# Last attention of a decoder: other units for the row maxima, values in one piece, shift rows in the ring of banks

### What does this kernel compute?

```python
qh = (q @ Wq + bq).reshape(B, LQ, HEADS, D_K).transpose(0, 2, 1, 3)     # 4 x 16 x 512 x 16
kh = (k @ Wk + bk).reshape(B, LKV, HEADS, D_K).transpose(0, 2, 1, 3)    # 4 x 16 x 1601 x 16
vh = (v @ Wv + bv).reshape(B, LKV, HEADS, D_K).transpose(0, 2, 1, 3)
scores = jnp.einsum('bhqd,bhkd->bhqk', qh, kh) * scale
attn = jax.nn.softmax(scores, axis=-1)
out = jnp.einsum('bhqk,bhkd->bhqd', attn, vh)
```

### What was edited?

In the last attention a unit now takes 512 keys instead of 401 or 398. The 65 keys that three such cuts leave over are taken for the four query tiles of a head together: four small products side by side in one bank and one reduction over 128x4x65. A group has 48 + 4 = 52 units in place of 64. A tile of keys has three turns instead of four, with the values product in one piece of 512 queries. The transposed shift rows take their place in the ring of three banks like a unit, four units into the next group's, and VectorE copies them out instead of ScalarE. The number of units done ahead, and the spreading of the first group's extra units, change too: they are spread over the first group instead of following its first scores. The causal attention, which shares the function, keeps its units and turns and gets the new way of the shift rows.

```diff
...
@@ -1566,29 +1566,34 @@
     q0 = lambda kt: kt * P if causal else 0
 
     CUTS = -(-NK // BANK)
-    KU = -(-NK // CUTS)
-    keys_of = lambda qt, e: (0, (qt + 1) * P) if causal else (e * KU, min((e + 1) * KU, NK))
-    units = [(h + j, qt, e) for h in range(0, G, 2) for qt in range(TB) for e in range(CUTS) for j in range(2)]
+    WHOLE, REST = divmod(NK, BANK)
+    if causal:
+        units = [(h + j, qt, 0) for h in range(0, G, 2) for qt in range(TB) for j in range(2)]
+    else:
+        units = [unit for h in range(0, G, 2)
+                 for unit in [(h + j, qt, e) for qt in range(TB) for e in range(WHOLE) for j in range(2)] +
+                 [(h + j, None, WHOLE) for j in range(2)]]
     U = len(units)
     R1 = 3
-    EARLY = U if causal else 26
-    LEAD = U if causal else 4
-    TURNS = 3 if causal else 4
+    EARLY = U if causal else 18
+    LEAD = U if causal else 5
+    TURNS = 3
     POINTS = TURNS * KT
-    M_POINT = 2 if causal else 34
-
-    def due(point):
-
-        return min(U, U * (point + 1) // POINTS + 1)
-
-    FIRST = due(M_POINT) - (U - EARLY)
-    assert 0 <= FIRST <= min(EARLY, U - R1) and (EARLY == U or due(M_POINT - 4) >= U - EARLY) and PAIRS % 2 == 0
-    ROUND = -(-(U + 1) // R1) * R1
-    KEPT = ROUND - U
-
-    def at(n):
-
-        return n + (n >= FIRST) * KEPT
+    BEHIND = 3 if causal else 4
+    LAST_POINT = POINTS * (U - EARLY) // U + 2
+    assert BEHIND < LEAD and EARLY >= LEAD
+
+    def due(point, count):
+
+        return min(count, count * (point + 1) // POINTS + 1)
+
+    def at(g, n):
+
+        return g * U + n + (max(g - 1, 0) + (n > BEHIND and g > 0))
+
+    def shift_at(g):
+
+        return at(g + 1, BEHIND) + 1 if g < GROUPS - 1 else at(g, U - 1) + 1
 
     COLS = G * TB
     VLOADS = 1 if NK % P == 0 else 2
@@ -1598,7 +1603,7 @@
         Vg = sb(name + "_V", [P, R, KT, G * VW], F32)
         PR = KT if causal else R
         Pr = sb(name + "_P", [P, PR, G, L], F32)
-        part = sb(name + "_part", [P, COLS, CUTS], F32)
+        part = sb(name + "_part", [P, 2, COLS, CUTS], F32)
         mx = sb(name + "_mx", [P, 2, COLS], F32)
         mh = sb(name + "_mh", [P, 2, 2, COLS // 2], BF16)
         mrow = sb(name + "_mrow", [2 * COLS, P], BF16)
...
@@ -1630,7 +1635,7 @@
             @block.sync
             def _(sp):
                 def maxima(g, u):
-                    sp.wait_ge(s_mrow, g + 1)
+                    sp.wait_ge(s_1free, shift_at(g) + 1)
                     for odd in range(2):
                         to = base(odd) + HALF
                         sp.dma_start(hb.q(u)[to:to + 2, 0:G // 2, :].rearrange("p h (t n) -> p (h t) n", n=P),
@@ -1699,40 +1704,37 @@
 
             @block.tensor
             def _(pe):
-                def bank_free(g, k):
-
-                    g_, k_ = (g, k - R1) if k >= R1 else (g - 1, k - R1 + ROUND)
-                    if (g_ < 0 or g == 0 and k_ < FIRST + KEPT and k_ >= FIRST):
-                        return
-                    if k_ == FIRST:
-                        pe.wait_ge(s_mrow, g_)
-                    elif k_ < FIRST:
-                        pe.wait_ge(s_1free, g_ * U + (k_ + 1))
-                    elif k_ < FIRST + KEPT:
-                        if g_ or FIRST:
-                            pe.wait_ge(s_1free, g_ * U + FIRST)
-                    else:
-                        pe.wait_ge(s_1free, g_ * U + (k_ - KEPT + 1))
+                def bank_free(place):
+
+                    if place >= R1:
+                        pe.wait_ge(s_1free, place - R1 + 1)
 
                 def unit(g, u, n, first):
 
                     if n == 0:
                         pe.wait_ge(hb.s_kq[u], 16 * hb.LOADS * (first + 1))
-                    bank_free(g, at(n))
+                    bank_free(at(g, n))
                     h, qt, e = units[n]
-                    k0, k1 = keys_of(qt, e)
-                    tile, to = base(h), place(h, 0)
-                    pe.matmul(slot(n)[:, 0:k1 - k0], hb.q(u)[tile:tile + HALF, to, qt * P:(qt + 1) * P],
-                              hb.k(u)[tile:tile + HALF, to, k0:k1], start=True, stop=True,
-                              tile_position=(tile, 0)).then_inc(s_1, 1)
-
-                def maxima(g):
-
+                    tile, to, out = base(h), place(h, 0), bank(at(g, n))
+                    if qt is None:
+                        for t in range(TB):
+                            last = pe.matmul(out[:, t * REST:(t + 1) * REST],
+                                             hb.q(u)[tile:tile + HALF, to, t * P:(t + 1) * P],
+                                             hb.k(u)[tile:tile + HALF, to, e * BANK:NK], start=True, stop=True,
+                                             tile_position=(tile, 0))
+                    else:
+                        width = (qt + 1) * P if causal else BANK
+                        last = pe.matmul(out[:, 0:width], hb.q(u)[tile:tile + HALF, to, qt * P:(qt + 1) * P],
+                                         hb.k(u)[tile:tile + HALF, to, e * BANK:e * BANK + width], start=True, stop=True,
+                                         tile_position=(tile, 0))
+                    last.then_inc(s_1, 1)
+
+                def shift(g):
+
+                    bank_free(shift_at(g))
                     pe.wait_ge(s_mh, g + 1)
-                    if g < GROUPS - 1:
-                        bank_free(g + 1, FIRST)
-                    pe.matmul(M_PS, mh[:, :, :, :].rearrange("p o e c -> p (o e c)"), env.identb,
-                              start=True, stop=True).then_inc(s_mt, 1)
+                    pe.matmul(M_PS(g), mh[:, :, :, :].rearrange("p o e c -> p (o e c)"), env.identb,
+                              start=True, stop=True).then_inc(s_1, 1)
 
                 def scores(g, u, kt, h, first):
                     p = (kt * G + h) // 2
@@ -1751,79 +1753,66 @@
                                              stop=(half == 1), tile_position=(tile, 0))
                     last.then_inc(s_2, 1)
 
-                def values(g, u, kt, first, part=0, parts=1):
+                def values(g, u, kt, first):
 
                     r = rows(kt)
-                    if kt == 0 and part == 0:
+                    if kt == 0:
                         pe.wait_ge(s_v[u], 16 * VLOADS * (first + 1))
                         pe.wait_ge(s_ot, g + 1)
-                    if part == 0 and causal:
+                    if causal:
                         pe.wait_ge(s_tri, g * KT + (kt + 1))
-                    elif part == 0:
+                    else:
                         pe.wait_ge(s_exp, g * PAIRS + (kt + 1) * (G // 2))
-                    c0, c1 = max(q0(kt), part * L // parts), (part + 1) * L // parts
                     for h in range(G):
-                        last = pe.matmul(O_PS[h * VW:(h + 1) * VW, c0:c1], Vg[0:r, u, kt, h * VW:(h + 1) * VW],
-                                         Pr[0:r, (u * KT + kt) % PR, h, c0 - q0(kt):c1 - q0(kt)],
-                                         start=(kt == 0 and part == 0), stop=(kt == KT - 1 and part == parts - 1),
-                                         skip_group_check=(parts > 1), tile_position=(0, h * VW))
-                    if part == parts - 1:
-                        last.then_inc(s_pv, 1)
+                        last = pe.matmul(O_PS[h * VW:(h + 1) * VW, q0(kt):L], Vg[0:r, u, kt, h * VW:(h + 1) * VW],
+                                         Pr[0:r, (u * KT + kt) % PR, h, 0:L - q0(kt)], start=(kt == 0), stop=(kt == KT - 1),
+                                         tile_position=(0, h * VW))
+                    last.then_inc(s_pv, 1)
 
                 def group(g, u, first, before, ahead):
 
                     after = [(1, n) for n in range(EARLY, U)] * (ahead >= 1) + [(2, n) for n in range(EARLY)] * (ahead >= 2)
+                    if not before:
+                        after = [(1, n) for n in range(LEAD, EARLY)] + after
                     done = 0
-                    late = 0
-                    if not before:
-                        after = [(1, n) for n in range(max(LEAD, FIRST), EARLY)] + after
-                        late = len(after) - U
-                    parts = TURNS - 2
                     for kt in range(KT):
                         for turn in range(TURNS):
                             point = kt * TURNS + turn
                             if turn == 0:
                                 scores(g, u, kt, 0, first)
-                            elif turn == TURNS - 2:
+                            elif turn == 1:
                                 scores(g, u, kt, 2, first)
-                            else:
-                                part = turn // 2 if parts == 2 else 0
-                                if kt >= 1:
-                                    values(g, u, kt - 1, first, part, parts)
-                                elif before:
-                                    values(g - 1, (u + R - 1) % R, KT - 1, None, part, parts)
```

(130 more changed lines are left out.)

### What did one profiled run look like?

One profiled execution on the slowest core, in us unless ns is written; L12 is line 12 of the kernel. 1 busy time (PEld: TensorE's weight loads), 2 busy tenths in 40 slices (PEclk: granted clock), 3 DMA queues, 4 the chain that ended last, 5 costly groups with the idle time before them and its releaser, 6 DMA issues. The chain is left out here.

```text
span 1700.3 us, 28460 instructions
## 1 busy us (share of the span) xinstructions
PE 1501.6 (88%) x11098; PEld 801.3 (47%) x11098; DVE 1098.6 (65%) x2514; ACT 771.0 (45%) x1030; POOL 333.6 (20%) x393
## 2 busy tenths in 40 slices
PE   6886789968999989669988599999999999999976
PEld 3454468854989876313336213333333333332455
DVE  4898135543122128668866498889898899894356
ACT  2443224421111102335663207777777777778531
POOL 3233300013000027633336300000000000000141
PEclk9987889979999989859999759999999999999998
DMA  9554400024788832953412811322223322220001
GB/s 350 177 163 148 134 1 1 1 81 170 260 288 295 284 119 84 297 187 109 117 33 73 241 36 36 82 60 59 59 62 87 85 60 59 59 60 1 1 1 50
DMA packets 149785, 190.01 MB, mean 112 GB/s; under 512 B 15723, under 2 KB 123775, under 8 KB 149522
## 3 DMA queue, kind: packets, MB, share of 16 engines
q1 hardware_dynamic: 136860, 154.84, 30.1%
q0 software_dynamic: 9200, 29.64, 5.6%
q10 hardware_dynamic: 3590, 3.70, 0.7%
HBM read 129.52 MB, written 58.34 MB: 110 GB/s over the span
## 5 line engine op out<-in xcount | busy, mean ns | idle before, releaser
L1863 DVE TENSOR_REDUCE xa_part<-psum 128x1 f32<-128x401 f32 (+1 forms) x1024 | 515.4, 567 | 69.5 <-PE psum L1725 69.3
L1834 ACT ACTIVATE xa_P<-psum 128x1024 f32<-128x1024 f32 (+1 forms) x416 | 425.9, 1024 | 154.7 <-PE psum L1749 150.9
L1725 PE MATMUL psum<-xa_K,sa_Q 48*128 48x401 bf16 (+1 forms) x1024 | 315.9, 351 | 21.2 <-PEq L1909 13.7
L1749 PE MATMUL psum<-sa_Q,xa_K 50*128 50x512 bf16 (+3 forms) x1664 | 303.8, 381 | 2.9 <-DMA sa_Q<-xa_mrow 2.9
L1766 PE MATMUL psum<-xa_P,xa_V 128*32 128x256 f32 (+1 forms) x3328 | 266.0, 391 | 4.1 <-issue 2.8
L1725 PEld LDWEIGHTS psum<-xa_K,sa_Q 48*128 48x128 bf16 x1024 | 90.0, 95 | 233.6 <-DVE xa_part L1863 201.9
L1766 PEld LDWEIGHTS psum<-xa_P,xa_V 128*32 128x32 f32 (+1 forms) x3328 | 66.1, 108 | 159.3 <-issue 89.0
L1860 DVE CUSTOM_DVE_ANT_0 psum<-psum,cf_sb 128x128 f32<-128x128 f32 (+3 forms) x256 | 118.1, 522 | 32.8 <-PE psum L1725 32.7
L1164 PEld LDWEIGHTS psum<-xtT,wgu 128*128 128x128 f32 x992 | 117.1, 194 | 5.8 <-issue 4.6
L1164 PE MATMUL psum<-xtT,wgu 128*128 128x128 f32 x992 | 117.5, 277 | 1.4 <-issue 0.8
L1666 POOL DMA_DIRECT2D xa_V<-vx x16 | 16.7, 1044 | 512.4 <-PE psum L1766 499.8
(11 more groups left out here) (230 smaller groups left out, 2137.8 us busy)
## 6 DMA issues: line engine op xcount, KB each, us to landing
wgu<-in_f_gu SPq DMA_DIRECT2D x31, 1024.0 KB
xa_K<-kx SPq DMA_DIRECT2D x192, 100.1 KB, 4.5
wdn<-in_f_dn SPq DMA_DIRECT2D x31, 512.0 KB
vx<-xv_v SPq DMA_DIRECT2D x48, 256.0 KB, 3.8
xa_V<-vx POOLq DMA_DIRECT2D x16, 768.0 KB, 6.6
sa_Q<-qs SPq DMA_DIRECT2D x64, 96.0 KB, 2.3
sa_K<-ks SPq DMA_DIRECT2D x64, 96.0 KB, 2.4
sa_Q<-qx SPq DMA_DIRECT2D x64, 96.0 KB, 2.3
```

What stands on the lines that cost most here:

```text
L1725: pe.matmul(slot(n)[:, 0:k1 - k0], hb.q(u)[tile:tile + HALF, to, qt * P:(qt + 1) * P], hb.k(u)[tile:tile + HALF, to, k0:k1], start=True, s ...
L1749: last = pe.matmul(out(j), hb.k(u)[tile:tile + depth, to, kt * P:kt * P + r], hb.q(u)[tile:tile + depth, to, q0(kt):L], start=(half == 0), ...
L1834: act.activation(Pr[0:r, (u * KT + kt) % PR, h:h + 2, 0:w_], S_PS(p)[0:r, :, 0:w_], ACT.Exp, scale=SCALE).then_inc(s_exp, 1)
L1863: dve.tensor_reduce(part[:, col, e:e + 1], slot(n)[:, 0:k1 - k0], AX, ALU.max).then_inc(s_1free, 1)
```

### How long did it take before?

| | before |
|---|---|
| time, median of 3 runs | 1705.9 us (1696.82 to 1707.89) |
| profiled execution | 1702.03 us, span 1700.3 us |
| granted TensorE clock, mean | 0.929 |
| busy in the span: PE / DVE / ACT | 1501.6 / 1098.6 / 771.0 us |
| L1863 row maxima, DVE | 515.4 us, x1024 |
| L1834 exp, ACT | 425.9 us, x416 |
| L1725 units, PE | 315.9 us, x1024 |
| L1749 scores, PE | 303.8 us, x1664 |
| L1766 values, PE | 266.0 us, x3328 |

### What was predicted before the run?

TensorE was taken to set the steady pace, with VectorE coming up close behind. Groups 42 us less, the start about 6 and about 1 us less: 1706 - 49 = 1657 us, range 1635 to 1682.

### Faster or slower?

The edit saved 4.4% of the run time.

The changed kernel takes 1629.71 us (median of 4, 1628.26 to 1633.99) against 1706.89 us for the kernel before in the same comparison: ratio 0.9562, 95% interval 0.9519 to 0.9605. The forecast of 1657 us, with 1635 as its lower end, gave too small a gain. The profiled execution took 1629.92 us, span 1628.2 us, 72.1 us under the span before.

A forecast was written before the change was run, and what follows sets the result against it.

The forecast's parts named there:

- each switch costs TensorE about 0.15 us: Last attention: filling and draining at each values/scores switch, about 0.15 us; one piece saves 3.9 us per group.
- VectorE comes up behind and the two engines can't both be full: Last attention, steady groups: TensorE and VectorE need about 32 us each; coupled by three banks, a group takes 33.2 us.
- The price of 0.60 us for 512 columns: VectorE in the last attention: one reduction of 512 columns takes about 0.60 us, 48 of them per group.
- The size of a group's fall: Last attention: a group falls from about 36 to 33.2 us, 2.9 us less, 42 us over about 14.5 groups.
- the causal loop stays within 2 us: Causal attention: the loop's time changes by no more than 2 us.
- The start: Last attention's start: spreading the 20-unit burst saves about 6 us; the first group's 64 units become about 1 us shorter.
- The strongest rival: Last attention: VectorE starves during 1 us of values; group 37.5 us, kernel 1720 us; slower by over 1% given 0.04.

### Why the forecast had the direction but too small a gain

**What caused the gain.** Of the 72.1 us between the two profiled spans, 53.0 lie in the steady and last groups of the last attention, whose group fell from 36.50 to 32.83 us. Two parts of the change make this together, the values product in one piece and the units of 512 keys, and neither does it alone. In us per group:

| | values in two pieces | values in one piece |
|---|---|---|
| 64 units of 401 keys | 36.47 | 36.15 |
| 52 units of 512 keys | 35.34 | 32.83 |

(The first cell also has the old way of the shift rows; with that and one piece a group took 36.36 us, so it counts for 0.2 us.)

One piece takes up to 3.94 us per group off TensorE's own need: a group took 35.34 us with two pieces, where TensorE was busy 99.35%, and 31.40 us with one, seen when VectorE reduced only half of each unit. Whether this shows in the time hangs on VectorE's supply. During the 1.0 us of a whole values product no unit comes. From the freeing of the last bank ahead of it to VectorE's start on the next unit 1.79 us pass with units of 401 keys and 1.88 us with units of 512 (read in the kernels with one piece and short units, and with two banks). What the filled banks hold for VectorE must cover this:

| values in one piece | banks hold, us | stretch, us | short by, us | tile of keys, us | VectorE's work in it, us | group, us |
|---|---|---|---|---|---|---|
| 401 keys, three banks | 3 x 0.483 = 1.45 | 1.79 | 0.34 | 2.76 | 5 x 0.483 = 2.42 | 36.15 |
| 512 keys, three banks | 3 x 0.60 = 1.80 | 1.88 | 0.08 | 2.49 | 4 x 0.60 = 2.40 | 32.83 |
| 512 keys, two banks | 2 x 0.60 = 1.20 | 1.88 | 0.68 | 3.08 | 4 x 0.60 = 2.40 | 39.96 |

In each row the tile of keys is longer than VectorE's work in it by what the banks are short, to 0.01 us. The stretches of the first and third row are read in those kernels themselves; only the second row, which takes over the 1.88 us, tests the rule. The trace lists the idle time as 0.08 us less (0.26 us in the first row, 0.60 us in the last, none in the second), as back to back one reduction is recorded until 0.08 us after the start of the next. So the changed kernel's ring covers the stretch almost, not fully.

**That each switch costs TensorE about 0.15 us: right in size, and in part luck.** The forecast took 0.15 us for each change between values and scores, 3.9 us per group, as an estimate without a sum behind it. The group of 35.34 us with two pieces and that of 31.40 us with one and halved reductions differ by 0.152 us for each of 26 switches; undisturbed tiles of keys alone, 2.66 and 2.40 us, give 0.13 us, and the rest is waiting in a few longer turns. The Trainium skill, TensorEngine Tiling (Array Packing), section Key Properties, says that changing the tiling mode drains TensorE. The values run in tiles of 128 rows by 32 columns and the scores and units in tiles of 64 rows by 128 columns, so every such change is one of mode; by that rule, the runs agree, with 0.13 to 0.15 us as the price here. Whether TensorE alone made the 36.47 us of the kernel before, at 97.7% busy, wasn't tried.

**That VectorE comes up behind and the two engines can't both be full: right.** The forecast had TensorE and VectorE at about 32 us each and a group at 33.2. A group takes 32.83 us, longer than either engine needs by itself. TensorE's own is 31.40 us. VectorE's own is about 30.8 us, an estimate: at the loop's start the 52 units of a group take it 30.35 us, from 961.70 to 992.05 in the changed kernel, and its four small steps on the maxima add about 0.5 us. The other 2 us are waits for units: 0.09 us at every tile of keys and three longer ones of 1.0 us together. Shorter reductions bring the group down to TensorE's 31.40 us, so it is the two engines with the ring between them, and not VectorE alone, that set the pace now. The price of 0.60 us for 512 columns held: at the loop's start 24 take 14.44 us. The Trainium skill, Vector Engine (DVE) Microarchitecture Reference, section Measured stream behaviour on trn2, gives 1.0417 ns per column and about 75 ns per instruction; an estimate by that page is 0.61 us for 512 columns and 0.49 for 401, and the runs agree, with 0.60 and 0.483.

**The size of a group's fall: wrong.** The forecast divided 100 us by a count of 78 ScalarE instructions, 28 per group, and took "about 36 us" for the kernel before; output copies lie 36.47 us apart. It arrived at 33.2 us, and 32.83 were measured. Between 36 and 33.2 lie 2.8 us, for which it wrote 2.9. It also left out what the units alone bring: with 512 keys and the values still in two pieces a group took 35.34 us, 1.1 us less. That may be the fewer changes to a unit and back, 52 for 64, but wasn't told apart from VectorE's shorter work and the new way of the shift rows. The fall was 3.67 us per group instead of 2.9, in all 53.0 us instead of 42. This is the larger of the two misses, by about 1 us.

**That the causal loop stays within 2 us: wrong.** It became 10.1 us shorter, a group 8.69 us in place of 9.32. The forecast gave no sum for this step; what moved from one engine to another there is a copy of about 0.27 us on either, and what it left out is the ring of three banks. In the kernel before, the shift row's bank was held until ScalarE had copied it, and the next place stayed empty; for that part of each group the units had two banks. With the old function for the causal loop alone the kernel took 1637.64 us and the causal group 9.32 us. With one empty place put back, and nothing else in this loop, it was 8.99 us: 0.31 of the 0.63 us. The other 0.32 us belongs to ScalarE's copy, to the order in which VectorE splits the maxima between units, or to the shift row's place, after the fourth unit in place of the fifth; these weren't told apart. Two of the fifteen steps of the kernel before took 10.7 us besides, and none in the changed kernel, which makes 2.8 of the 10.1 us; why is open.

**The start: right.** The first scores come 0.9 us earlier (forecast 1), and the first group is 5.4 us shorter (forecast 6).

**The strongest rival, that VectorE starves behind the whole product: the mechanism is real, at the other width.** It was priced, without a sum, at 37.5 us per group for the changed kernel, with the slower reductions of 512 columns as the reason. The longer reductions are what keeps the starving away: with units of 401 keys it holds the group at 36.15 us, and with 512 it costs 0.09 us per tile of keys.

The sum: 49 us were forecast; 11 us are missing in the groups, 10 in the causal loop, 0.7 us too many at the start, and about 3 us lie in parts that the change doesn't touch. The median of the kernel before also lies 4.9 us above its profiled execution (1706.89 and 1702.03 us), the changed one's does not. Either of the two misses alone would have left the time inside the range; both together bring the forecast to about 1636 us, at its lower end, and the rest lies outside the change.

### What carries over to other kernels?

A ring of buffers between a producer and a consumer is judged in time, not in places: the number of buffers times the consumer's time per buffer must cover the stretch from the freeing of a buffer, through the producer's longest other work, to the next filled one. What it is short by is lost each time round (0.34, 0.08 and 0.68 us in the three kernels above). So lengthening one block of the producer (here to save switches) and widening what a buffer holds belong together, and either alone can measure as next to nothing. Take the length of a period from two equal events of the trace, not from a count in a window, and when a shared helper changes, look at the waits of all of its users.

### What was not expected of the hardware?

With the values in one piece and short units both engines stood still for a part of each tile of keys: TensorE was busy 95.0% of the time and VectorE 89.7%. High busy shares of both are no sign that nothing is left: the changed kernel does more in the same time at 98.6% and 96.7%. Nor do they show what is left: VectorE's 96.7% of 32.83 us is 31.7 us busy, while its own work is about 30.8 us by the estimate above, and the 0.09 us that it waits at each tile stand in no line of the timeline. And one bank of PSUM fewer costs 7.1 us in a group of 32.83, about twice what the whole change brought per group.
